# Layer 1 of a graph network: one buffer wait of GpSimd for two batches of gathers

### Which function is being tuned?

```python
h = x @ w.T;  rh = r_feat @ w_r.T
e = leaky_relu(s_src[src] + s_dst[dst] + s_rel)
m = segment_max(e, dst);  ex = exp(e - m[dst])
alpha = ex / segment_sum(ex, dst)[dst]
agg = segment_sum(alpha[:, None] * (h[src] + rh), dst)
```

### What was edited?

The wait ahead of an even batch asks for one more finished batch, and the odd batch that follows has no wait of its own.

```diff
             for b in range(NR):
                 s = b % UN
                 m = TP if b == NBF else 128
-                if b >= UN:
-                    e.wait_ge(bd, b - UN + 2)
+                if b >= UN and b % 2 == 0:
+                    e.wait_ge(bd, b - UN + 3)
                 for r in range(4):
                     c = 4 * b + r
                     e.indirect_dma_start(GS[0:m, s, r, 0:wide], None, table,
```

### Where does the old version spend its time?

The page is one execution under the profiler, slowest core; times in us unless marked ns, Lnnn a source line. Parts: engine busy times, 40 slices in busy tenths (PEclk is TensorE's granted clock), DMA queues, the critical chain, the costliest instruction groups (busy, mean ns, idle before and its releaser), DMA issues. The chain is left out here.

```text
span 9492.4 us, 218958 instructions
## 1 busy us (share of the span) xinstructions
PE 7140.8 (75%) x59496; PEld 6157.6 (65%) x59895; DVE 6195.7 (65%) x20052; ACT 3267.6 (34%) x9071; POOL 4357.0 (46%) x5518
## 2 busy tenths in 40 slices
PE   5944676799687787777776987775987775987767
PEld 5844666566466665556666776665976664886665
DVE  7999666533566666666666775556875556875556
ACT  4733222244222222222223540002640004667775
POOL 0000555400466666666643555553655561555551
PEclk8965777799666667766678998887998886998897
DMA  0001444311233333333334875556875553885553
GB/s 21 2 2 39 113 113 114 92 38 36 73 85 85 85 85 86 85 85 85 84 97 167 287 253 162 162 163 145 338 291 163 161 166 113 318 322 163 162 161 116
DMA packets 640403, 1262.20 MB, mean 133 GB/s; under 512 B 121109, under 2 KB 179133, under 8 KB 639897
## 3 DMA queue, kind: packets, MB, share of 16 engines
q1 hardware_dynamic: 418919, 704.46, 22.6%
q0 software_dynamic: 199040, 544.46, 21.2%
q10 hardware_dynamic: 22196, 10.20, 0.4%
HBM read 780.96 MB, written 477.75 MB: 133 GB/s over the span
## 5 line engine op out<-in xcount | busy, mean ns | idle before, releaser
L1214 POOL DMA_INDIRECT GS<-t1d,KI x1564 | 1483.9, 949 | 1033.8 <-issue 441.5
L1106 PE MATMUL PS<-w,GS 128*128 128x128 f32 x6128 | 891.9, 310 | 338.5 <-DVE w L1005 278.0
L1106 PE MATMUL PS<-w,AREA 128*128 128x128 f32 x6048 | 882.4, 311 | 338.4 <-DVE w L1005 283.9
L1106 PEld LDWEIGHTS PS<-w,GS 128*128 128x128 f32 x6128 | 838.6, 220 | 392.0 <-DVE w L1005 318.5
L1106 PEld LDWEIGHTS PS<-w,AREA 128*128 128x128 f32 x6048 | 829.7, 220 | 390.4 <-DVE w L1005 323.5
L1005 DVE TENSOR_TENSOR w<-PS,KI 128x512 f32<-128x512 f32 x964 | 666.7, 692 | 318.3 <-issue 306.6
L2549 PE MATMUL PS<-AREA 128*128 128x128 bf16 x13392 | 840.5, 219 | 22.9 <-ACT GS L2475 7.0
L2549 PEld LDWEIGHTS PS<-AREA 128*128 128x128 bf16 x13392 | 790.0, 98 | 78.3 <-issue 4.5
L2524 DVE TENSOR_SCALAR AREA<-PS,w 128x1024 bf16<-128x1024 bf16 x558 | 716.1, 1284 | 159.1 <-DMA w<-dend 80.2
L2493 POOL TENSOR_TENSOR AREA<-AREA,w 128x192 int32<-128x192 int32 x1116 | 528.1, 504 | 471.6 <-PE PS L2549 294.6
L1665 ACT ACTIVATE w<-PS,w 128x48 f32<-128x48 f32 x1564 | 341.7, 301 | 1095.5 <-PE PS L1660 567.0
(11 more groups left out here) (431 smaller groups left out, 14230.8 us busy)
## 6 DMA issues: line engine op xcount, KB each, us to landing
xbuf<-GS SPq DMA_DIRECT2D x558, 512.0 KB
XR<-in_edge_attr SPq DMA_DIRECT2D x780, 256.0 KB
pbuf<-AREA SPq DMA_DIRECT2D x482, 256.0 KB
GS<-t1d,KI POOLq DMA_INDIRECT x1564
AREA<-t2d ACTq DMA_DIRECT2D x121, 64.0 KB
GS<-xbuf,KI POOLq DMA_INDIRECT x484
keyd<-AREA POOLq DMA_INDIRECT x482
AREA<-xbuf,KI POOLq DMA_INDIRECT x480
```

Of the source, the lines that this page charges most:

```text
L1106: i = e.matmul(PS[:, s % 3, 0:128], feats(s)[0:m, r, 0:D], SELW[s % 3][0:m, width * r:width * r + 128], start=(r == 0), stop=(r == 3))
L1214: e.indirect_dma_start(GS[0:m, s, r, 0:wide], None, table, bass.IndirectOffsetOnAxis(ap=idx[0:m, c:c + 1].bitcast(U32), axis=0)).then_inc( ...
```

### How fast was the old version?

| | before |
|---|---|
| time, median of 3 runs | 9494.05 us (9490.05 to 9498.82) |
| profiled execution, its own time | 9494.13 us |
| its span in the profile | 9492.4 us |
| mean granted TensorE clock | 0.807 |
| TensorE matmul busy | 7140.8 us (75%) |
| VectorE busy | 6195.7 us (65%) |
| ScalarE busy | 3267.6 us (34%) |
| GpSimd busy | 4357.0 us (46%) |
| GpSimd, the gathers of L1214 | 1483.9 us in 1564 instructions |

### What was expected?

The prediction took the recurrence of TensorE, VectorE and ScalarE to bound the step; fewer GpSimd waits gave nothing back, and half of 137 us of late data, about 70 us, made 9560 us, range 9440 to 9720 us.

### Faster or slower?

New time over old: 1.0523, so slower.

The change made the kernel slower: 9997.66 us median against 9496.88 us, a ratio of 1.0523 [1.0512, 1.0535]. The whole loss lies in layer 1. Its gathers ran from 2419.2 to 4867.1 us before and run from 2433.3 to 5383.9 us now, so a pair of batches takes 15.1 us in place of 12.6; from its last gather to the end of the span it is 4625 us before and 4615 us after. Eight runs of either kernel lie within 0.3% of one another.

The account below looks back on a forecast made before the run.

Parts of the forecast that it names:

- the later start: Layer 1's even batch starts one step later, its reader waits 0.7 us for each of 195 pairs; half counted, about 70 us.
- it isn't what the others wait for: GpSimd's gathers in layer 1 arrive early, so taking waits from GpSimd shortens nothing on the path.
- The slack: In layer 1, some 6 us between the even batch's gathers and VectorE's reader L1651, gone with the change.
- GpSimd sets the pace, and halving its pauses saves 1 us a pair: Gathers and pause make layer 1's 6.1 us step; 195 pairs save about 1 us each, about 9300 us; faster: chance 0.20.

### Why was the prediction wrong?

The prediction was slower by 0.7%, 9560 us, with a range up to 9720 us. The direction held, the size didn't: 9997.66 us.

**The main cause.** While GpSimd sends gathers without a break, results of TensorE's matmuls reach VectorE, ScalarE, SyncE and GpSimd late, in most rows only 1 to 2 us after the last gather. Before the change four gathers (4.7 us) were mostly followed by a pause; now eight run for 9.7 us, TensorE gets about one step through in that time, and the second step of the pair runs behind the row. A pair takes 15.1 us in place of 12.6, 195 times. Three runs isolate this. With the later wait for every batch, and four gathers a time as a rule, the kernel took 1.0078 of the time before; with the eight in a row but a pause of about 2 us in the middle, 1.0179; with the second four replaced by a plain DMA of the same bytes from SyncE, 0.9617. The change itself stands at 1.0523.

The time follows the number of unbroken rows of eight gathers (those under 0.7 us apart): 44 before the change, 61 with the later wait for every batch, 82 with the pause, 192 after the change, and 192 again when each row of eight waited for an earlier matmul of TensorE's step, which took 1.0539. So the later start by itself costs at most some 0.8% here, part of which may be the 17 more rows of eight, and the unbroken rows, by difference, the rest, some 4.4%.

**The step that failed: "it isn't what the others wait for".** From VectorE's first reader of gathered rows, whose engine sat idle before it once in 391 times, the prediction took it that the gathers were off the path, and so gave their sending no price. That row of the trace is true and answers another question: it says that the data came early. What GpSimd does while it sends was on the path all the same. With the gathers of every second batch left out under the old wait, the kernel before fell from 9410.89 to 8859.75 us, and with the unbroken rows of the change the unpriced sending came to some 4.4%. The trace of before held the sign: VectorE's reduction of 4012.93 us waited for a transpose that TensorE had begun at 4010.27 us and that takes 0.33 us, and GpSimd's next gather started 0.12 us later. I took the step for the pace of TensorE, VectorE and ScalarE alone. A small slip beside it: four gathers take GpSimd 4.7 us and not 5.0, which counts the 0.3 us gap behind the last one twice, in the gathers and in the pause.

**The term that held: the later start.** The slack did vanish as forecast: VectorE's reader waited for data 150 times, 0.7 us each, 106.8 us in all. That half of such waiting would count, about 70 us, was a guess. The later wait for every batch did cost 72 us (9579.56 against 9507.8 us), but that match is luck in part: it delays twice as many batches, VectorE waited 348.0 us for data in that run, and there were more rows of eight. With half of the gathers left out, the same later wait for the even batches costs 215 us (9074.38 against 8859.75 us, one run each). No run has this price alone.

**The rival: GpSimd sets the pace, and halving its pauses saves 1 us a pair.** Half right. GpSimd did set the pace, but the pauses that the change removes were not overhead: TensorE's results came through in them.

**What remains open.** The wait for an earlier matmul, which I expected to win 3.3 us a pair, won nothing (1.0539), and some held results came through within its rows; the picture of one fixed tail that one can step over is too simple. Where the results are held (in TensorE, whose recorded ends are modelled, on the way of its counts, or in the memory that they go through) no run here shows, nor whether GpSimd's sending or the scattered reads do it. The Trainium skill's page "SBUF — State Buffer", section "Who interferes with whom", says of the engines' ports to the SBUF that TensorE and ScalarE "never wait on anyone". In these traces a reader of a 0.33 us transpose that is recorded as over starts 5.5 us behind it in the later part of a row of gathers, and 0.04 us behind one at the start of a row; whether a port has a part in that, no run here shows. TensorE also ran at a lower clock: between 2500 and 4500 us the granted clock was 0.67 before and 0.58 after, nearer to the lower of its two levels, 1.2 GHz, and the matmuls of L1717 took 428 ns on average in place of 377. That is part of the 3.5 us behind each row and was not separated from it, but the clock isn't the main cause: in the same stretch it was 0.63 with the wait for an earlier matmul, at 1.0539, and 0.64 with the pause and with the later wait for every batch, at 1.0179 and 1.0078. Here the two rows, before and then after (stretch, its length, busy us and instructions of TensorE, its weight loads, VectorE, ScalarE, GpSimd; granted clock, DMA share, GB/s):

```profile
2500.00:4500.00 2000.00, 1584.28 (x7968) 1220.43 (x7969) 1243.57 (x5422) 501.57 (x2227) 1212.41 (x1278) 0.67 0.32 85
```

```profile
2500.00:4500.00 2000.00, 1458.81 (x6609) 1122.46 (x6608) 1060.27 (x4493) 417.54 (x1849) 1000.73 (x1058) 0.58 0.28 70
```

### What carries over to other kernels?

That nobody waits for a transfer's data doesn't take its sending off the path: leave half of it out and see whether the time moves, as it did here by 5.9%. Gaps between rows of GpSimd's indirect gathers can be the time in which TensorE's results get through, so don't merge them without looking at what the readers of TensorE's results wait for. When the reader of a matmul starts microseconds after the matmul is recorded as over, line that delay up with GpSimd's timeline before calling TensorE slow.

### What did the runs show of the hardware?

TensorE's results came late while GpSimd sent indirect DMAs, by 5.5 us in the pair shown, and not for the bytes: the same bytes by SyncE, from fixed rows and beside the even batches' gathers, cost nothing (0.9617 against 0.964 with those bytes left out). In the 126 rows of eight between 2500 and 4400 us of the changed kernel, the counts of TensorE's instructions that ended in the first 3.5 us of a row rose on time, and those of all but one of the later ones in the row rose over 0.5 us late. The Trainium skill's page "DMA: Bandwidth & Descriptors", section "SWDGE vs HWDGE vs iDMA", says that descriptors of a DMA issued from GpSimd are computed by software on its cores and those of one issued from SyncE by hardware; the traces agree so far as they go, since GpSimd is busy 0.946 us for each gather of 128 rows and has no instruction for SyncE's loads. A wait that is met by the time GpSimd reaches it costs nothing: before the change, where two rows of four ran together, the gap at the wait was the same 0.30 us as between two gathers. Row by row, in the kernel before:

```profile
4035.71 0.95 POOL L1214 DMA_INDIRECT GS<-t1d,KI  x1 [0.30 <-issue]
4036.96 0.94 POOL L1214 DMA_INDIRECT GS<-t1d,KI  x1 [0.30 <-issue]
```
